# Reordering the first loads and the turning of the nodes in a fused graph-network kernel

**Profile.** The page is one execution under the profiler, slowest core; times in us unless marked ns, Lnnn a source line. Parts: engine busy times, 40 slices in busy tenths (PEclk is TensorE's granted clock), DMA queues, the critical chain, the costliest instruction groups (busy, mean ns, idle before and its releaser), DMA issues.

```text
span 339.4 us, 3936 instructions
## 1 busy us (share of the span) xinstructions
PE 331.7 (98%) x1519; PEld 226.4 (67%) x1519; DVE 134.1 (40%) x272; ACT 68.0 (20%) x131; POOL 26.3 (8%) x24
## 2 busy tenths in 40 slices
PE   7999999999999999999999999999999999999996
PEld 4598555655565565567787569968554656667784
DVE  3724033203320323424514579998505124042522
ACT  2201001100110012111222145343000123215133
POOL 1000107920011001000000200000000000000000
PEclk9999999999999999999999999999999999999999
DMA  7999999999986879784799899998888034000001
GB/s 292 387 405 420 381 286 406 425 421 424 382 323 229 302 279 327 249 319 178 261 385 427 335 424 427 420 408 316 318 314 290 0 130 148 2 0 0 2 0 46
DMA packets 14694, 94.07 MB, mean 277 GB/s; under 512 B 2708, under 2 KB 3348, under 8 KB 5880
## 3 DMA queue, kind: packets, MB, share of 16 engines
q1 hardware_dynamic: 14248, 93.47, 71.9%
q10 hardware_dynamic: 432, 0.41, 0.4%
HBM read 93.48 MB, written 0.39 MB: 277 GB/s over the span
## 4 chain that ended last, share of the span: by engine, by line
PE 93%; DVE 3%; DMA 1%; issue 1%; ACT 0%; DVEq 0%; SPq 0%; ACTq 0%
PE B L281 61%; PE B L559 7%; PE B L239 4%; PE B L272 3%; PE B L728 3%; PE B L547 2%; PE B L331 2%; PE B L739 1%; PE B L356 1%; DMA X<-in_x 1%; PE B L343 1%; DVE st L1007 1%; PE B L300 1%; PE B L325 1%; PE B L450 1%
## 5 line engine op out<-in xcount | busy, mean ns | idle before, releaser
L281 PE MATMUL B<-ring,nodT 128*128 128x384 f32 x216 | 72.1, 487 | 0.4 <-ACT nodT L783 0.4
L281 PEld LDWEIGHTS B<-ring,nodT 128*128 128x128 f32 x216 | 40.0, 190 | 26.1 <-ACT nodT L783 0.7
L281 PE MATMUL B<-ring,zh 128*128 128x384 f32 x132 | 44.0, 488 | 0.2 <-DVE zh L1104 0.2
L281 PEld LDWEIGHTS B<-ring,zh 128*128 128x128 f32 x132 | 24.4, 190 | 16.7 <-DVE zh L1104 1.5
L281 PE MATMUL B<-ring,xnt 128*128 128x384 f32 x96 | 34.4, 507 | 0.0
L281 PEld LDWEIGHTS B<-ring,xnt 128*128 128x128 f32 x96 | 18.9, 201 | 12.6 <-issue 1.7
L559 PE MATMUL B<-nodT,ring 128*128 128x128 f32 x216 | 26.4, 279 | 0.0
L559 PEld LDWEIGHTS B<-nodT,ring 128*128 128x128 f32 x216 | 25.6, 192 | 1.0 <-issue 0.5
L281 PE MATMUL B<-ring,agg 128*128 128x384 f32 x72 | 23.7, 486 | 0.0
L780 ACT ACTIVATE std<-mv,eps 128x1 f32<-128x1 f32 x8 | 2.4, 295 | 91.0 <-DVE mv L1014 57.2
L1253 DVE RECIPROCAL ept<-agg 128x384 f32<-128x384 f32 x8 | 20.4, 2554 | 0.3
(11 more groups left out here) (257 smaller groups left out, 388.4 us busy)
## 6 DMA issues: line engine op xcount, KB each, us to landing
ring<-in_chunks SPq DMA_DIRECT2D x63, 1152.0 KB, 8.8
moe<-in_moe_w SPq DMA_DIRECT2D x1, 3072.0 KB, 26.4
vec<-in_vecs SPq DMA_DIRECT2D x1, 2304.0 KB, 11.8
early<-in_chunks SPq DMA_DIRECT2D x2, 1152.0 KB, 15.0
moe<-in_edge SPq DMA_DIRECT2D x1, 2048.0 KB, 12.4
blk<-in_bias_rows SPq DMA_DIRECT2D x2, 768.0 KB, 18.3
moe<-in_moe_w SPq DMA_DIRECT2D x1, 1536.0 KB, 19.6
vec<-in_bias_rows SPq DMA_DIRECT2D x1, 1152.0 KB, 25.2
```

The costliest lines, as they stand in the source:

```text
L281: last = mm(bank[:, 0:HALF], lhsT[:, k, :], chunk[:, k * HALF:(k + 1) * HALF], start=start and k == 0, stop=stop and k == KT - 1)
```

**Old kernel.**

| | before |
|---|---|
| median of 3 runs | 341.0 us (340.67 to 341.23) |
| profiled execution | 341.11 us, span 339.4 us |
| TensorE matmul busy | 331.7 us (98%) |
| VectorE, ScalarE, GpSimd busy | 134.1, 68.0, 26.3 us |
| granted TensorE clock | 1.0 |
| chain that ended last, by engine | PE 93%, DVE 3%, DMA 1%, issue 1% |
| moved by DMA | 94.07 MB, mean 277 GB/s |

**Task.**

```python
xn = _layernorm(x, axis=-1)
# first graph network on xn
nodes = node_features @ Wn.T + bn
edge_proj = edge_features @ We.T + be
for l in range(L):                                    # L = 3
    msgs = nodes[src] + nodes[dst] + edge_proj
    agg = jax.ops.segment_sum(msgs, dst, num_segments=n)
    combined = jnp.concatenate([nodes, agg], axis=-1)
    h = combined @ W1[l].T + b1[l]
    h = jax.nn.relu(_layernorm(h, ln_g[l], ln_b[l]))
    nodes = h @ W2[l].T + b2[l] + nodes
qkv = nodes @ Wqkv.T + bqkv
...
x = x + gnn(xn) + mix(xn)                             # then experts, a GAT round, a mixer, a second expert layer
```

**Change tried.** The first third of chunk one goes from ScalarE's queue to SyncE's, behind x, and SyncE issues the rest of the chunk when the second half of x has landed. ScalarE waits for the first half of x before it issues the two index lists, and issues the bias column `bec` as well, which SyncE issued before. For the first layer the nodes are turned ahead of the edge projection; for the later layers and for the attention behind them, they are turned inside the last unit of the layer before, between its fourth and its fifth step. The copies of the turned nodes move accordingly on ScalarE and VectorE.

```diff
--- before.py
+++ after.py
@@ -162,6 +162,8 @@
             def load(slot, index):
                 sp.dma_start(ring[:, slot, :], chunks[index]).then_inc(S(f"slot{slot}"), 16)
 
+            sp.dma_start(ring[:, 0, 0:CH // 3], chunks[0][:, 0:CH // 3]).then_inc(S("front0_loaded"), 16)
+            sp.wait_ge(S("x1_loaded"), 16)
             sp.dma_start(ring[:, 0, CH // 3:CH], chunks[0][:, CH // 3:CH]).then_inc(S("slot0"), 16)
             load(1, 1)
             sp.dma_start(edg, edge.rearrange("(p t) k -> p t k", t=ET)).then_inc(S("edge_loaded"), 16)
@@ -174,8 +176,6 @@
 
             rows(rows1[:, 0:2, :], B_BN, 2).then_inc(S("bn_loaded"), 16)
             sp.dma_start(we, w_edge.rearrange("p (k f) -> p k f", k=2)).then_inc(S("we_loaded"), 16)
-            sp.dma_start(bec[:, :], be_row.rearrange("a (k p) -> p (a k)", p=P), allow_slow_non_contiguous=True
-                         ).then_inc(S("we_loaded"), 16)
             load(2, 2)
             load(3, 3)
             sp.dma_start(col[:, :], cols).then_inc(S("cols_loaded"), 16)
@@ -335,8 +335,10 @@
             pe.wait_ge(S("b5_free"), 1)
 
             mm(B[5][:, 2 * P:3 * P], halfs, apT[:, :], start=True, stop=True).then_inc(S("deg_done"), 1)
+            for h in range(2):
+                pe.wait_ge(S("nodes_ready"), h + 1)
+                transposes(tiles(nodes, h), B[6 + h]).then_inc(S("nodes_tr"), 1)
             pe.wait_ge(S("b4_free"), 1)
-            pe.wait_ge(S("nodes_ready"), 2)
             for f in range(KT):
                 o = B[2 + f // 3][:, f % 3 * P:(f % 3 + 1) * P]
                 for k in range(2):
@@ -346,9 +348,6 @@
             pe.wait_ge(S("deg_saved"), 1)
 
             with pe.Fori(0, L_GNN) as l:
-                for h in range(2):
-                    pe.wait_ge(S("nodes_ready"), 2 * l + (h + 1))
-                    transposes(tiles(nodes, h), B[6 + h]).then_inc(S("nodes_tr"), 1)
                 for h in range(2):
                     pe.wait_ge(S(f"b{4 + h}_free"), l + 1)
                     for i in range(3):
@@ -384,12 +383,12 @@
                 c = C_LOOP + 6
                 ring_unit(c, l + c // SLOTS, B[3], hT, start=True)
                 c = C_LOOP + 7
-                ring_unit(c, l + c // SLOTS, B[5], xnT, start=True)
-
-
-            for h in range(2):
-                pe.wait_ge(S("nodes_ready"), 2 * L_GNN + h + 1)
-                transposes(tiles(nodes, h), B[6 + h]).then_inc(S("nodes_tr"), 1)
+                ring_unit(c, l + c // SLOTS, B[5], xnT, start=True, ks=range(4))
+                for h in range(2):
+                    pe.wait_ge(S("nodes_ready"), 2 * l + (h + 3))
+                    transposes(tiles(nodes, h), B[6 + h]).then_inc(S("nodes_tr"), 1)
+                ring_unit(c, l + c // SLOTS, B[5], xnT, ks=range(4, KT))
+
 
             def qkv_unit(i, bank):
                 ring_unit(C_QKV + i, (C_QKV + i) // SLOTS, bank, nodT, start=True)
@@ -791,9 +790,11 @@
             def piece(row, i):
                 return row[:, PIECES[i][0] * P:PIECES[i][1] * P]
 
-            act.dma_start(ring[:, 0, 0:CH // 3], chunks[0][:, 0:CH // 3]).then_inc(S("front0_loaded"), 16)
+            act.wait_ge(S("x0_loaded"), 16)
             act.dma_start(sd_i[:, 1, :], dst.rearrange("(p t) -> p t", t=ET)).then_inc(S("index_loaded"), 16)
             act.dma_start(sd_i[:, 0, :], src.rearrange("(p t) -> p t", t=ET)).then_inc(S("index_loaded"), 16)
+            act.dma_start(bec[:, :], be_row.rearrange("a (k p) -> p (a k)", p=P), allow_slow_non_contiguous=True
+                          ).then_inc(S("we_loaded"), 16)
             act.wait_ge(S("selx_set"), 1)
             A(gate[0:96, 0:1], selx[:, 0:1], ACT.Sqrt)
             act.wait_ge(S("selx_set"), 2)
@@ -807,9 +808,9 @@
             save(eat.rearrange("p k n -> p (k n)"), B[4][:, 0:2 * P], "b4_free")
             act.wait_ge(S("cols_loaded"), 16)
 
+            act.wait_ge(S("nodes_tr"), 1)
+            save(flat(nodT, 0), h3(B[6]), "nodT0_saved")
             with act.Fori(0, L_GNN) as l:
-                act.wait_ge(S("nodes_tr"), 2 * l + 1)
-                save(flat(nodT, 0), h3(B[6]), "nodT0_saved")
                 root(l + 2)
                 act.wait_ge(S("z_tr"), 2 * l + 1)
                 for f in range(3):
@@ -819,11 +820,11 @@
                     last.then_inc(S("hT0_saved"), 1)
                 act.wait_ge(S("units_done"), l * 8 + (C_LOOP + 5))
                 A(mix[:, bass.ds(l, 1), 0:HALF].rearrange("p a n -> p (a n)"), h3(B[4]), ACT.Copy).then_inc(S("b4_free"), 1)
+                act.wait_ge(S("nodes_tr"), 2 * l + 3)
+                save(flat(nodT, 0), h3(B[6]), "nodT0_saved")
                 act.wait_ge(S("units_done"), l * 8 + (C_LOOP + 8))
                 A(mix[:, bass.ds(l, 1), HALF:D].rearrange("p a n -> p (a n)"), h3(B[5]), ACT.Copy).then_inc(S("b5_free"), 1)
 
-            act.wait_ge(S("nodes_tr"), 2 * L_GNN + 1)
-            save(flat(nodT, 0), h3(B[6]), "nodT0_saved")
             ex = early[:, 1, 0:2 * D]
             act.wait_ge(S("elu_min_ready"), 1)
             A(ex, ex, ACT.Exp).then_inc(S("elu_exp_ready"), 1)
@@ -1075,13 +1076,13 @@
                 last.then_inc(S("ept_saved"), 1)
             dve.wait_ge(S("ept_saved"), 2)
 
+            dve.wait_ge(S("nodes_tr"), 2)
+            V.tensor_copy(flat(nodT, 1), h3(B[7])).then_inc(S("nodT1_saved"), 1)
             per_layer = 6
             c0 = chain[0]
             with dve.Fori(0, L_GNN) as l:
                 chain[0] = c0
                 base[0], in_loop[0] = l * per_layer, True
-                dve.wait_ge(S("nodes_tr"), 2 * l + 2)
-                V.tensor_copy(flat(nodT, 1), h3(B[7])).then_inc(S("nodT1_saved"), 1)
                 for h in range(2):
                     dve.wait_ge(S("agg_done"), 2 * l + (h + 1))
                     V.tensor_tensor(flat(agg, h), h3(B[4 + h]), flat(eptT, h), ALU.add).then_inc(S("agg_saved"), 1)
@@ -1108,12 +1109,12 @@
                     dve.wait_ge(S("units_done"), l * 8 + (C_LOOP + 6 + h))
                     n = halves(nodes)[h]
                     V.tensor_tensor(n, h3(B[2 + h]), n, ALU.add).then_inc(S("nodes_ready"), 1)
+                dve.wait_ge(S("nodes_tr"), 2 * l + 4)
+                V.tensor_copy(flat(nodT, 1), h3(B[7])).then_inc(S("nodT1_saved"), 1)
             assert chain[0] == c0 + per_layer
             base[0], chain[0], in_loop[0] = 0, c0 + per_layer * L_GNN, False
 
 
-            dve.wait_ge(S("nodes_tr"), 2 * L_GNN + 2)
-            V.tensor_copy(flat(nodT, 1), h3(B[7])).then_inc(S("nodT1_saved"), 1)
             dve.wait_ge(S("b4_free"), L_GNN + 1)
             dve.wait_ge(S("b5_free"), L_GNN + 1)
             ex = early[:, 1, 0:2 * D]
```

**Effect.** Run time went up by 1.5%.

| | before | after |
|---|---|---|
| median | 340.86 us (340.67 to 341.23, 4 runs) | 346.32 us (344.35 to 348.28, 4 runs) |
| ratio to before | | 1.0154, 95% interval 1.0123 to 1.0185 |
| profiled execution | 341.11 us, span 339.4 | 348.28 us, span 346.6 |

The change makes the kernel slower by about 1.5%.

What follows compares the result with a forecast made beforehand. TensorE was taken to bound the kernel nearly everywhere, so only its waits count. Start plus 0.5, behind the third layer minus 0.4, layers' turns plus 0.1: plus 0.2, so 341.2 us, range 339.6 to 342.0.

Steps and rivals of the forecast that it cites:

- the held-back rest of chunk one would still be in time: At the start: the rest of chunk one and the indices should still be in time; no term in the sum.
- The root at 6.4 to 6.9 us: At the start: ScalarE loads the root's table only after x and three issues; loses 0.2 to 0.7 us, most likely 0.5.
- Minus 0.41 behind the third layer: Behind the third layer: nodes turned inside the last unit are saved before it ends, removing TensorE's 0.41 us idle.
- Plus 0.1 for the banks freed later: In the layers' turns: the 0.49 us bank-freeing copy has only the aggregation's first half to hide behind; plus 0.1 in all.
- Nothing gained before the first layer: Before the first layer: transposes fill the 0.25 us wait for ScalarE but delay edge projection and VectorE's copy; nothing gained.
- The strongest way to the other side: At the start: table load not behind the issues, x brings 0.8; with the 0.41, 339.8 us; chance of faster 0.28.

**Why the prediction was wrong.**

The forecast was 341.2 us, within 339.6 to 342.0; the kernel took 346.32.

**The step that failed: that the held-back rest of chunk one would still be in time, and that nothing else hung on it.** The prediction asked of each shifted transfer only whether its own user waits, and put the hold at nothing in its sum. The users it named were nearly in time: at the start TensorE waited 0.2 us for a chunk, and not for the matrices made of the indices. But the prediction did not follow the queue behind them. From about 11 us on the transfers are busy all the time, and what SyncE's queue has not moved by then it hardly makes up: it moved 400 GB/s before and 404 with the change from 11 to 40 us. By 11 us the changed kernel had moved 237 GB/s instead of 326, 0.98 MB less. The ninth chunk, the second half of the first layer's W2, stands behind some 18 MB by the sizes of the issues. Before the change it landed at 56.7 us, with the unit ahead of it finished by 57.41: less than a microsecond to spare. With the change it landed at 61.36, TensorE waited 5.1 us, its granted clock fell to 0.50, and the next products cost 3.1 us more.

This late chunk is the main cause of the measured outcome, and runs show it. Putting back only the start, with the new turning kept, gave 340.89 us (ratio 0.9993, 0.9977 to 1.0009) and a ninth chunk at 56.2. Keeping of the new start only the first third behind x and the held-back rest gave 347.32 (ratio 1.015, 1.0083 to 1.0217), with a wait of 4.9 us for the ninth chunk. Keeping all of the change, but with the attention's bias rows and the selector (1488 KB) behind the ninth chunk and GpSimd's conversion behind the normalization, gave 340.28 (ratio 0.9979, 0.9967 to 0.9991) and no such wait. That last kernel also spares VectorE a meeting with GpSimd that the kernel before has (0.76 us in place of 0.36 for one operation, for which TensorE waited 0.18), so its 0.2% is not all the change's own.

The Trainium skill, DMA: Bandwidth & Descriptors, section Queues, rings and completion order, says that each DMA engine takes the descriptors of a ring in order. The traces here agree: the ninth chunk was issued at 38.92 and landed at 61.36, behind the bias rows and the selector that were issued ahead of it (57.5 and 58.5 by the list of issues).

**The root at 6.4 to 6.9 us: a term mis-sized.** The prediction put 0.5 us into the sum because ScalarE would issue three transfers and load the root's table only after x. The mechanism held: the table load stood behind three issues, at 4.75, and ate what x had gained. But x's first half came at 3.34, not at the estimated 3.6 to 4.0, and the root started at 6.15, against 6.19 before: no loss. In the two traces TensorE even reached the first layer 0.67 us sooner (32.12 against 32.79), since the 24 products of the first two chunks took 9.68 us before and 4.67 and 4.14 now. That gain cannot be put down to the change: with the old start and the new turning the same products took 8.24.

**Minus 0.41 behind the third layer: right.** The prediction took off TensorE's wait for ScalarE's copy of the turned nodes there. With the nodes turned inside the last unit, TensorE runs from that unit into the attention without a break.

**Plus 0.1 for the banks freed later: mis-sized.** The prediction let the copy that frees a bank hide almost wholly behind the first half of the aggregation. The second half waits for it: the aggregation takes 1.61 us in place of 1.34, twice, plus 0.54. With the 0.41 the turning comes out even, as the run with the turning alone shows.

**Nothing gained before the first layer: right.** The prediction expected the transposes to fill one wait and make another. TensorE's 0.25 us for ScalarE are gone, and it waits 0.41 for VectorE's copy of the turned nodes.

**The strongest way to the other side** was put on the faster side: a table load that does not stand behind the issues. The way that came was a slower one, and no price was named for it.

What is left open: why the stretch from 40 to 58 us, with the same transfers, moves 338 GB/s before and 332 with the start put back, but 281 with the change, 265 with the first third and the hold alone, and 333 in the quick execution with the bias column back on SyncE's queue, while the DMA share is 1.03 in all five. It makes half of the ninth chunk's delay. How far it varies between executions of one kernel was not traced. The start varies: kernels whose start is that of the change moved 226, 237 and 270 GB/s up to 11 us. Two of 23 executions of the kernel before in one comparison took 346.4 and 346.6 us; that these two fell off the same edge was not looked at. Nor do the runs part the first third behind x from the hold: the kernel without the hold lost its time in other ways.

**What to carry to other kernels.**

When a load is held back, ask not only whether its own user waits, but what stands behind it in the same queue. Here the transfers stayed busy, so a gap at the start (0.98 MB) was handed on to the later ones (0.12 MB made up by 40 us), and one with little slack paid. List for each later chunk when it lands and when it is used; the ninth of more than 60 ring loads had under 1 us. A wait of TensorE costs more than its length if the granted clock falls behind it (5.1 us of wait, 3.1 us of slow products).

**What the runs showed of the hardware.**

GpSimd held up VectorE in a way that set the time of whole runs. Two normalizations of 128x384 float32 from SBUF to SBUF took 0.87 us alone, 2.65 beside GpSimd's conversion, and 5.72 beside its 4.54 us subtraction and the conversion behind it; a maximum of 128x384 took 0.36 alone and 2.71 beside the subtraction. It was not a slowing in proportion: in the traces of five kernels, six times, the held-up operation ended 0.21 to 0.22 us behind the end of GpSimd's instruction. GpSimd was not slowed, with 2.10 and 4.54 us beside VectorE as without. Operations that read PSUM kept their 1.05 us for three. The Trainium skill, GPSIMD Engine Reference, section 1. Specifications, says that GpSimd shares its SBUF interfaces with VectorE, with contention for some kinds of VectorE's instructions. The traces agree that there is contention.

Small transfers landed later when they were issued behind large ones, though on another queue: the two 8 KB index lists took 4.2 and 5.9 us to landing before the change, and 9.4 and 13.0 us where the large transfers on SyncE's queue were not held back and the lists were issued behind x.
